# Gated answers of the second experts: scattered as separate tensors, or added in DRAM to the rows of the normalised tokens

### What is the reference?

```python
# x: tokens after the second attention's norm, 4096 rows of 256
gates = softmax(x @ router_w + router_b)           # 8 experts, top 2, capacity 640
h = gelu(einsum('ecd,edh->ech', buf, w1) + b1)      # buf: up to 640 tokens per expert
out = einsum('ech,ehd->ecd', h, w2) + b2
y = sum over a token's valid experts of gate * out
result = layernorm(x + y)
```

### Which lines change?

The attention stage no longer fills `answers1`, which is gone; `normed1` gets 640 more rows, one for each slot that may hold no token. The scatter of a tile becomes an indirect DMA that adds to the rows of `normed1`. Since a token's row may be written by two experts, GpSimd waits at each expert's first tile for the scatters of the expert before. `row` is now the smaller of the token's number and a spill row. `combine` loads `normed1`, one tensor, and has no additions; the load of `normed1` during the experts is gone. SBUF buffers for the tokens and answers shrink accordingly.

```diff
 # attend
-                name, width = (("slots0", D), ("slots1", ROW), ("answers1", D))[r]
+                name, width = (("slots0", D), ("slots1", ROW))[r]
...
                         fill(0, 2 * j + p)
-                        fill(2, 2 * j + p)
 # experts_one, SyncE
-            for u in range(UNITS):
-                src = dram["normed1"].rearrange("(u n q) d -> u q n d", u=UNITS, q=P)
-                sp.dma_start(y1[:, u], src[u]).then_inc(y1_in, 16)
 # experts_one, GpSimd
+            pool.iota(spill[:], [[P, TL]], base=T, channel_multiplier=1,
+                      allow_small_or_imprecise_dtypes=True).then_inc(spilled, 1)
             for n in range(N):
                 e, i = n // TL, n % TL
+                if e and i == 0:
+                    pool.wait_ge(scattered[(e - 1) % 2], 16 * TL * ((e + 1) // 2))
                 pool.wait_ge(row_ready, e + 1)
                 hold(pool, y_ready, n + 1)
                 pool.indirect_dma_start(
-                    dram["answers1"], bass.IndirectOffsetOnAxis(ap=row[e % 2][:, i:i + 1], axis=0),
-                    ys[e % 2][:, i, :], None, bounds_check=K * T - 1, oob_is_err=False)\
+                    dram["normed1"], bass.IndirectOffsetOnAxis(ap=row[e % 2][:, i:i + 1], axis=0),
+                    ys[e % 2][:, i, :], None, bounds_check=T + C - 1, oob_is_err=True, compute_op=ALU.add)\
                     .then_inc(scattered[e % 2], 16)
 # experts_one, VectorE, place
-                d.did(dve.tensor_scalar(offset[:], other, float(e), float(T), ALU.is_equal, ALU.mult))
...
-                dve.tensor_tensor(row[e % 2][:], offset[:], token, ALU.add).then_inc(row_ready, 1)
+                dve.tensor_tensor(row[e % 2][:], token, spill[:], ALU.min).then_inc(row_ready, 1)
 # combine, SyncE
             for u in range(UNITS):
-                for k in range(K):
-                    src = dram["answers1"].rearrange("(k u n q) d -> k u q n d", k=K, u=UNITS, q=P)[k, u]
-                    sp.dma_start(ans[u][k][:], src).then_inc(ans_in[u], 16)
+                src = dram["normed1"][0:T].rearrange("(u n q) d -> u q n d", u=UNITS, q=P)
+                sp.dma_start(y[u][:], src[u]).then_inc(y_in[u], 16)
 # combine, VectorE
-            dve.wait_ge(y1_in, 16 * UNITS)
             for v in range(UNITS // GROUP):
                 for u in range(GROUP * v, GROUP * v + GROUP):
-                    dve.wait_ge(ans_in[u], 16 * K)
-                    for other in (y1[:, u], ans[u][1][:]):
-                        d.did(dve.tensor_tensor(ans[u][0][:], ans[u][0][:], other, ALU.add))
-                        d.hold()
+                    dve.wait_ge(y_in[u], 16)
                     for i in range(NT):
-                        d.did(norm.statistics(dve, u % GROUP * NT + i, ans[u][0][:, i, :]))
+                        d.did(norm.statistics(dve, u % GROUP * NT + i, y[u][:, i, :]))
```

More of the change, by code:

```diff
@@ L322, in attend @@
     NLOAD = (HALVES + 1) * len(TERMS) + 1
-    PIECES = [rt["E"] * rt["C"] * D // (P * FILL) for rt in ROUTERS] + [ROUTERS[1]["K"] * T * D // (P * FILL)]
-    assert PIECES == [2 * ((N - 1) // NBUF - 1), (N - 1) // NBUF, 2 * ((N - 1) // NBUF - 1)]
+    PIECES = [rt["E"] * rt["C"] * D // (P * FILL) for rt in ROUTERS]
+    assert PIECES == [2 * ((N - 1) // NBUF - 1), (N - 1) // NBUF]
     with ExitStack() as ctx:
@@ L1538, in store @@
                 sp.wait_ge(y1_ready, u + 1)
-                dst = dram["normed1"].rearrange("(u n q) d -> u q n d", u=UNITS, q=P)
+                dst = dram["normed1"][0:T].rearrange("(u n q) d -> u q n d", u=UNITS, q=P)
                 sp.dma_start(dst[u], y1[u % 2][:, :, 0:D]).then_inc(stored[u % 2], 16)
@@ L2178, in _, with experts_one @@
             d.wait()
-def experts_one(nc, c, ew, dram, y1, y1_in):
+def experts_one(nc, c, ew, dram):
     rt = ROUTERS[1]
@@ L2200, in experts_one @@
         row = [st.sb(f"row{p}", [P, TL], I32) for p in range(2)]
-        offset, first = st.sb("offset", [P, TL]), st.sb("first", [P, TL])
+        spill, first = st.sb("spill", [P, TL]), st.sb("first", [P, TL])
         gate = [st.sb(f"gate{p}", [P, TL]) for p in range(2)]
@@ L2210, in experts_one @@
         y_done, y_ready, biased = st.sem("y_done"), st.sem("y_ready"), st.sem("biased")
-        own, row_ready = st.sem("own"), st.sem("row_ready")
+        own, row_ready, spilled = st.sem("own"), st.sem("row_ready"), st.sem("spilled")
         block = ctx.enter_context(nc.Block())
@@ L2332, in answer @@
                                   ALU.mult).then_inc(y_ready, 1)
+            dve.wait_ge(spilled, 1)
             copy_x(0)
@@ L2340, in _, with combine @@
             answer(N - 1)
-def combine(nc, dram, y1, y1_in, out_dram):
-    K = ROUTERS[1]["K"]
+def combine(nc, dram, out_dram):
     GROUP = 2
-    NX = 4
     with ExitStack() as ctx:
         st = Stage(nc, ctx, "g")
-        ans = [[st.sb(f"ans{u}_{k}", [P, NT, D]) for k in range(K)] for u in range(UNITS)]
-        y = [st.sb(f"y{p}", [P, NT, D]) for p in range(NX)]
+        y = [st.sb(f"y{u}", [P, NT, D]) for u in range(UNITS)]
         norm = Moments(st, "norm", GROUP * NT)
-        ans_in = [st.sem(f"ans_in{u}") for u in range(UNITS)]
-        stored = [st.sem(f"stored{p}") for p in range(NX)]
-        own, y_ready = st.sem("own"), st.sem("y_ready")
+        y_in = [st.sem(f"y_in{u}") for u in range(UNITS)]
+        stored, own, y_ready = st.sem("stored"), st.sem("own"), st.sem("y_ready")
         block = ctx.enter_context(nc.Block())
@@ L2368, in _ @@
                 dst = out_dram.rearrange("(u n q) d -> u q n d", u=UNITS, q=P)
-                sp.dma_start(dst[u], y[u % NX][:]).then_inc(stored[u % NX], 16)
-            for p in range(NX):
-                sp.wait_ge(stored[p], 16 * UNITS // NX)
+                sp.dma_start(dst[u], y[u][:]).then_inc(stored, 16)
+            sp.wait_ge(stored, 16 * UNITS)
         @block.scalar
@@ L2377, in _ @@
                 act.wait_ge(norm.ready, v + 1)
-                if u >= NX:
-                    act.wait_ge(stored[u % NX], 16 * (u // NX))
                 for i in range(NT):
                     m = u % GROUP * NT + i
-                    ins = act.activation(y[u % NX][:, i, :], ans[u][0][:, i, :], ACT.Identity,
+                    ins = act.activation(y[u][:, i, :], y[u][:, i, :], ACT.Identity,
                                          bias=norm.shift[v % 2][:, m:m + 1], scale=norm.rs[v % 2][:, m:m + 1])
@@ L2418, in build @@
     scratch("slots1", (ROUTERS[1]["E"] * ROUTERS[1]["C"], ROW))
-    scratch("answers1", (ROUTERS[1]["K"] * T, D))
-    scratch("normed1", (T, D))
+    scratch("normed1", (T + ROUTERS[1]["C"], D))
     tokens = ins["x"].rearrange("b s d -> (b s) d")
@@ L2439, in build @@
             layer_one(nc, c, w, ew, ins, dram, gidx, gate)
[L2440 to L2443, removed]
+            experts_one(nc, c, ew, dram)
+            combine(nc, dram, out.rearrange("b s d -> (b s) d"))
 _WEIGHTS = {"wq0": "L0_attn_WQ", "wk0": "L0_attn_WK", "wv0": "L0_attn_WV", "wo0": "L0_attn_WO",
```

### Where does the old version spend its time?

How to read it: one execution, slowest core, us unless ns; L and a number is a source line. 1 busy time by engine, 2 the same in 40 slices (tenths; PEclk the granted TensorE clock), 3 DMA queues, 4 the chain that set the end, 5 groups by cost and what they waited for, 6 DMA issues and landing times. The chain is left out here.

```text
span 2232.9 us, 40084 instructions
## 1 busy us (share of the span) xinstructions
PE 1799.6 (81%) x13152; PEld 1300.3 (58%) x13152; DVE 990.4 (44%) x2697; ACT 818.2 (37%) x1717; POOL 487.4 (22%) x583
## 2 busy tenths in 40 slices
PE   6949988999997555499999999268888854999980
PEld 4513333333332444499999998146656654999970
DVE  3337877878774487111110110357766441111117
ACT  3404555555555221133333332134434321333322
POOL 3321111111111166200000000634554222111110
PEclk9958999999999676699999999589999976999995
DMA  5892655665731652499999996553433305224006
GB/s 162 256 149 41 142 106 130 133 111 114 160 50 30 186 171 67 158 340 346 342 342 346 343 345 221 172 86 75 103 83 59 47 22 175 87 85 136 17 16 222
DMA packets 312258, 344.71 MB, mean 154 GB/s; under 512 B 57796, under 2 KB 276091, under 8 KB 311488
## 3 DMA queue, kind: packets, MB, share of 16 engines
q1 hardware_dynamic: 297920, 316.81, 50.7%
q0 software_dynamic: 14208, 26.06, 4.2%
HBM read 252.36 MB, written 94.80 MB: 155 GB/s over the span
## 5 line engine op out<-in xcount | busy, mean ns | idle before, releaser
L597 ACT ACTIVATE a_prob<-a_ps 128x1024 f32<-128x1024 f32 (+3 forms) x384 | 301.7, 810 | 289.9 <-PE a_ps L521 287.2
L632 DVE TENSOR_REDUCE a_mpart<-a_ps 128x1 f32<-128x512 f32 (+3 forms) x432 | 271.3, 666 | 47.8 <-PE a_ps L512 28.2
L509 PE MATMUL a_ps<-a_kop,a_qop 96*128 96x512 bf16 (+3 forms) x768 | 249.7, 347 | 48.8 <-DMA a_val<-s_values 28.7
L1297 ACT ACTIVATE e_hT<-e_ps_h,ew_b 128x128 f32<-128x128 f32 x512 | 146.3, 369 | 308.2 <-PE e_ps_h L1273 308.2
L509 PEld LDWEIGHTS a_ps<-a_kop,a_qop 96*128 96x128 bf16 x768 | 76.4, 100 | 256.6 <-DVE a_mpart L632 150.9
L1894 POOL DMA_INDIRECT m_ans<-s_answers,k_gidx x96 | 91.7, 955 | 516.2 <-POOLq L2435 482.9
L521 PE MATMUL a_ps<-a_qop,a_kop 98*128 98x512 bf16 (+3 forms) x768 | 186.8, 332 | 16.5 <-issue 13.2
L622 POOL TENSOR_SCALAR_AFFINE_SELECT a_prob<-a_prob 128x512 f32<-128x512 f32 x128 | 81.6, 637 | 494.3 <-ACT a_prob L597 494.3
L536 PE MATMUL a_ps_o<-a_prob,a_val 128*32 128x512 f32 (+3 forms) x1536 | 163.3, 505 | 0.6 <-POOL a_prob L622 0.3
L2284 ACT ACTIVATE f_hT<-f_ps_h,ew_b 128x128 f32<-128x128 f32 x320 | 91.4, 369 | 189.3 <-PE f_ps_h L2266 189.3
L632 DVE TENSOR_REDUCE a_mlow<-a_ps 128x1 f32<-128x384 f32 (+3 forms) x176 | 107.8, 640 | 79.9 <-PE a_ps L512 74.0
(11 more groups left out here) (259 smaller groups left out, 2809.9 us busy)
## 6 DMA issues: line engine op xcount, KB each, us to landing
ew_w<-w SPq DMA_DIRECT2D x68, 1024.0 KB, 8.5
e_w<-w SPq DMA_DIRECT2D x64, 1024.0 KB, 8.2
a_qop<-s_qparts SPq DMA_DIRECT2D x192, 64.0 KB, 4.2
a_kop<-s_kparts SPq DMA_DIRECT2D x96, 128.0 KB, 4.7
f_w<-w SPq DMA_DIRECT2D x12, 1024.0 KB, 7.6
s_values<-p_vpad SPq DMA_DIRECT2D x32, 256.0 KB, 3.6
a_val<-s_values SPq DMA_DIRECT2D x16, 512.0 KB, 7.5
s_slots<-a_empty SPq DMA_DIRECT2D x8, 1024.0 KB, 10.1
```

Of the source, the lines that this page charges most:

```text
L509: mm = pe.matmul(dst, qop[p][0:KR, q // QT, h0 + h, (q % QT) * P:(q % QT + 1) * P], kop[p][0:KR, h0 + h, k0:k0 + kn], start=True, stop=not ...
L597: act.activation(prob[:, n % 4, 2 * u:2 * u + 2, 0:w], ps_2[u][:, :, 0:w], ACT.Exp, scale=DK ** -0.5).then_inc(exped, 1)
L632: dve.tensor_reduce(dst, src, AX.X, ALU.max).then_inc(maxed, 1)
L1297: act.activation(hT[t][:, f, :], ps_h[t][f // 4][:, f % 4, :], ACT.Gelu, bias=b1[:, e, f:f + 1]).then_inc(gelu_done, 1)
```

### How fast was the old version?

| what | before |
|---|---|
| time, median of 3 runs (lowest to highest) | 2248.59 us (2240.16 to 2253.67) |
| time of the profiled execution | 2235.4 us |
| span of the profiled execution | 2232.9 us |
| mean granted TensorE clock | 0.896 |
| TensorE busy, share of the span | 81% |
| VectorE busy, share of the span | 44% |
| TensorE busy and clock, 1900 to 2150 us | 250 of 250 us, 1.00 |
| TensorE's waits from 100 to 760 us for a row DMA of the attention | 1.9 us in all |

### Did it help?

Change in run time: -1.2%.

| what | before | after |
|---|---|---|
| time, median (lowest to highest) | 2246.77 us (2240.16 to 2253.67, 4 runs) | 2220.84 us (2217.34 to 2222.37, 4 runs) |
| time of the profiled execution | 2235.4 us | 2222.1 us |
| span of the profiled execution | 2232.9 us | 2220.3 us |
| VectorE busy in the span | 990.4 us | 969.5 us |
| GpSimd busy in the span | 487.4 us | 510.6 us |

The changed kernel is faster: its time is 0.9882 of that before, with a 95% interval from 0.9849 to 0.9915, or 26 us less.

The account below looks back on a forecast made before the run. The prediction took TensorE to bound the kernel until about 2167 us and VectorE's work in the last stage to set the end. Its terms, 21 + 1.5 - 2, gave about 20.5 us less: 2228 us, range 2217 to 2239 us.

Parts of the forecast that it names:

- VectorE sets the end of the last stage: Tail after the last scatter: VectorE runs almost without gaps from 2180.16 us, ScalarE and stores trailing by some 7 us.
- The removed leg: Last stage: sixteen additions leave VectorE's chain, 9.8 and 9.7 us plus about a microsecond of waits, together 20 to 21 us.
- A smaller first load wins 1 to 2 us: Start of the last stage: the first unit needs one 512 KB tensor, not two, saving 1 to 2 of 5.5 us.
- The adding scatter gives back 1 to 3 us: Last scatter: it now reads and writes DRAM, so its 2.4 us to landing may double, costing 1 to 3 us.
- The wait at each expert's first tile costs nothing: Expert stage: no cost as long as a scatter lands before the next tile's issue, 7.0 us later.
- The feared queue of adding scatters: Expert stage: scatters at 8.5 us each back up 40 tiles by 60 us, giving 2288 us; slower by over 0.5%: 0.05.
- The dropped fill and the dropped load of the tokens bring nothing: Ahead of the tail: both lie where TensorE hardly waits for DMA, so dropping them gains nothing.
- The sum: Whole kernel: 21 + 1.5 - 2, about 20.5 us less, giving 2228 us.

### Why was the prediction right?

**The main cause.** The change won because it takes the sixteen additions that sum three tensors, 9.8 + 9.7 us, out of VectorE's chain in the last stage, where no other engine's work hides them. With sixteen additions of a zero tile put back into the changed kernel the time was 2241.03 us, 0.9986 (0.9971 to 1.0) of the kernel before. With only the additions left out of the kernel before, loads and fills kept, it was 2219.18 us, as fast as the changed kernel's 2220.84 us. Below, the tail is the stretch from the start of the last scatter to the end: 64.43 us before and 42.98 us after.

**VectorE sets the end of the last stage: right.** The prediction held that from its first addition on VectorE runs almost without gaps, and that ScalarE and the stores trail it by some 7 us. From VectorE's first work to its last shift the kernel before takes 45.10 us and the changed one 24.05 us. What trails behind is 7.64 and 7.54 us. The removed leg was put at 20 to 21 us and measured 21.05 us.

The Trainium skill, on the page "VectorE: DVE Perf Modes" in the section on the TRN2 errata, gives (N + 151)/0.96 ns for a float32 addition of N elements per partition; as an estimate from it, 1024 elements take 1224 ns. The trace agrees, with a mean of 1225 ns for the additions of the two answers and 1213 ns for those with the tokens.

**A smaller first load wins 1 to 2 us: right.** VectorE's wait from the first load's issue fell from 5.48 to 3.76 us. With the additions of zeros put back it was 3.80 us and no other leg of that tail became shorter by more than 0.05 us, so this is all that halving the loads brings as long as the additions are there. Without the additions, loads of 8 MB began to show: in the kernel before without additions VectorE waited 6.42 us and then 1.46 us for the second unit, and its tail was 46.22 us instead of the changed kernel's 42.98 us.

**The adding scatter gives back 1 to 3 us: right.** The stretch from the last scatter's start to the first load grew from 6.21 to 7.63 us. With the scatters storing instead of adding it was 6.22 us, so the add alone costs this. The median scatter landed after 3.8 us instead of 2.4, where the prediction had let it double.

**The wait at each expert's first tile costs nothing: right.** The prediction wanted a scatter to land before the next tile's. Of the 40 the slowest, the first of the stage, landed after 6.8 us. At the seven places where the wait stands, 7.9 us lie between the two scatters (2145.09 and 2152.99 us at the last), and each time it was VectorE's answer that ended GpSimd's idle time, not a scatter. TensorE's turns of the second experts take 275.3 us from first to last with and without the wait.

**The feared queue of adding scatters didn't form.** The prediction's way to end slower was scatters that occupy their queue for longer than the 7.0 us between tiles. Between 2060 and 2150 us the packets of thirteen of them took 16.6% of the time of the 16 DMA engines, 0.166 x 90 / 13 = 1.15 us each, far from 7.0, and the median one landed after 3.8 us.

**The dropped fill and the dropped load of the tokens bring nothing: right for the fill.** With the 8 MB fill put back the time was 2219.39 us. TensorE's one long wait for a DMA in the attention, 28.7 us for the values, is as long in the kernel before as in the changed one. The load of the tokens wasn't put back by itself; but the kernel before without its additions keeps it and was as fast as the changed kernel, and TensorE's turns of the second experts took 275.1 us in it, and 275.3 us without the load.

**The sum.** By the traces 21.05 + 1.72 + 0.10 - 1.42 = 21.45 us were won in the tail; 20.5 had been predicted. The measured 2220.84 us lie some 7 us below the middle of the forecast, 2228 us. Of these 1.8 us come from its starting point, a median of 2248.59 us over three runs that is 2246.77 over four; 1 us comes from the sum; and 4.5 us are left, since the medians differ by 26 us and the tails by 21.45. They aren't the fill, with which put back the kernel was no slower, and they need not belong to the change: in 13 and 8 more runs the medians of the kernel before were 2243.47 and 2243.66 us, only 22.6 to 22.8 us above the changed kernel's, though these were not run beside it. The time of the kernel before goes with TensorE's granted clock: of the 13 runs the fastest, 2236.19 us, had a mean of 0.896 and the slowest, 2250.88 us, of 0.888. So the mechanism brought the time into the range, and most of the last microseconds can be the spread of runs. One thing stays open: the kernel that only lacks the additions was 6 us further ahead than its tail, with a clock of 0.899 to 0.900 in all its runs, where a tail shorter by 18 us at the clock of 0.50 that idle TensorE shows from 2180 us on in the kernel before would raise the mean of 0.891 by an estimated 0.003 only.

**The spans alone would mislead.** Between the two first traces the span fell by 12.6 us only, since the second attention's stage took 499.5 us in that of the kernel before and 509.6 us in that of the changed one. A second trace of the unchanged kernel had 512.6 us for it, and the changed kernel with the fill put back 501.5 us, so this was no price of the change.

### What carries over to other kernels?

Price an addition by the stage in which it stands: 19.5 us on VectorE in a tail that no other engine's work hides were 21 us of that tail with the gaps between them, while GpSimd's 23 us more in a stage that TensorE fills cost nothing but the last scatter's 1.4 us. A scatter that adds in DRAM is a way to move such sums under another engine's work. In this kernel the rows within a scatter differ, and an expert's first scatter waits for those of the expert before; no run here shows what happens without that. When two single traces are compared, compare the legs of the stage that was changed, and take a second trace of the unchanged kernel before explaining a difference elsewhere. A few more runs of it are worth as much: here its median moved from 2248.59 us over three runs to 2243.47 over 13.

### What did the runs show of the hardware that was not expected?

An indirect DMA of 128 rows of 1 KB that adds in DRAM took GpSimd 1.54 us against 0.97 us for one that stores, and landed after 3.8 us against 2.4. It went in 144 packets against 48, and these took 1.15 us of the 16 DMA engines against 0.37 us, both three times as much. The Trainium skill's page "DMA: Bandwidth & Descriptors", in the section on the anatomy of a GpSimd DMA, puts one at 2.0 us plus bytes over 436 GB/s, by which 128 KB take an estimated 2.3 us. The storing scatter agrees with its 2.4 us; the adding one, with 3.8 us, doesn't.

The stage of the second attention, from the last turn of the first experts to the first turn of the second, took from 499.5 to 514.4 us over the traces, and 499.5 and 512.6 us in two traces of one kernel. TensorE's mean granted clock over the stage was 0.84 and 0.81 of the 2.4 GHz level in these two, between that level and the 1.2 GHz one, and it was busy 341.9 and 356.9 us for the same matrix products. Its idle time in the stage was nearly the same, 157.7 and 155.7 us. What grants the one or the other to the same instructions wasn't found.
